# Extra matmuls of identities ahead of some of the turns of probabilities in a fused two-layer kernel

## The diff under test

`filled(g)` gives a number of products of identities for each step: one each in steps 0, 1 and 2 of batch 1; none in batches 0, 2 and 3; and in batches 4 to 7 two each in steps 0, 1 and 7 and one each in steps 4 and 6. That is 3 + 4 * 8 = 35 products. They are issued in `turns`, into bank 6, after the wait for the copy of the turn before (`turn_copied`) and ahead of the wait for the exponentials (`exp_done`); these two waits change places. Nothing reads what the products write: the turn that follows overwrites it.

```diff
+def filled(g):
+
+    b, m = g // TWOS, g % TWOS
+    if b == 1:
+        return 1 if m < 3 else 0
+    return 0 if b < CUT else 2 if m in (0, 1, TWOS - 1) else 1 if m in (4, 6) else 0
...
-        def fill(n):
+        def fill(n, to=None):
...
             for _ in range(n):
-                pe.matmul(bank[3][:].rearrange("p (i n) -> p i n", i=4), identb[:],
+                pe.matmul((bank[3] if to is None else to)[:].rearrange("p (i n) -> p i n", i=4), identb[:],
                           identb[:].rearrange("p (o n) -> p o n", o=1).to_broadcast([P, 4, P]), start=True, stop=True)
...
         def turns(g):
+            wait(pe, turn_copied, g)
+            fill(filled(g), bank[6])
             pe.wait_ge(exp_done, g + 1)
-            wait(pe, turn_copied, g)
```

## The program it belongs to

```python
xn = _layernorm(x, axis=-1)
...
scores = jnp.einsum('bqhd,bkhd->bhqk', Q, K)
scores = jnp.where(causal[None, None], scores, -jnp.inf)
attn = jax.nn.softmax(scores.astype(jnp.float32), axis=-1).astype(X.dtype)
out = jnp.einsum('bhqk,bkhd->bqhd', attn, V).reshape(B, S, D)
return out @ Wo.T + bo
```

## Where the time went without the edit

| what | value |
|---|---|
| median time of three runs | 1028.65 us |
| the profiled execution's own time | 1032.82 us |
| its span | 1031.1 us |
| TensorE (PE) busy | 976.0 us, 95% |
| VectorE (DVE) busy | 685.8 us, 67% |
| ScalarE (ACT) busy | 564.0 us, 55% |
| GpSimd (POOL) busy | 401.5 us, 39% |
| mean granted TensorE clock | 0.985 |
| TensorE idle ahead of the turns, ended by ACT's exponentials | 15.2 us of 16.5 us from 700 us on |

### Profiler output for the unedited kernel

How to read it: one execution, slowest core, us unless ns; L and a number is a source line. 1 busy time by engine, 2 the same in 40 slices (tenths; PEclk the granted TensorE clock), 3 DMA queues, 4 the chain that set the end, 5 groups by cost and what they waited for, 6 DMA issues and landing times. The chain is left out here.

```text
span 1031.1 us, 22916 instructions
## 1 busy us (share of the span) xinstructions
PE 976.0 (95%) x7996; PEld 818.7 (79%) x7996; DVE 685.8 (67%) x1606; ACT 564.0 (55%) x1328; POOL 401.5 (39%) x407
## 2 busy tenths in 40 slices
PE   4999999999999999999999999997979989999887
PEld 3888888888888888888888888876757679976664
DVE  6866655665665666656665666789587746668776
ACT  7545545544544554544554555447657846665543
POOL 6425223423432432423422333575435630036651
PEclk9999999999999999999999999999889999999889
DMA  6500100100100100010010000001101235532220
GB/s 214 218 1 1 53 1 1 52 0 0 51 0 0 50 0 0 0 51 0 0 51 0 0 1 2 1 26 58 63 16 47 78 111 181 181 124 83 82 83 21
DMA packets 29036, 49.05 MB, mean 48 GB/s; under 512 B 3293, under 2 KB 23773, under 8 KB 28893
## 3 DMA queue, kind: packets, MB, share of 16 engines
q1 hardware_dynamic: 25899, 39.81, 11.5%
q0 software_dynamic: 3072, 8.39, 2.6%
HBM read 34.43 MB, written 18.87 MB: 52 GB/s over the span
## 5 line engine op out<-in xcount | busy, mean ns | idle before, releaser
L494 POOL TENSOR_TENSOR gated_lo<-gated,gated_hi 128x512 fp32r<-128x512 f32 x63 | 81.7, 1297 | 344.9 <-ACT gated_hi L629 344.9
L725 DVE SCALAR_TENSOR_TENSOR gated<-th,two 128x512 f32<-128x512 f32 x64 | 44.0, 688 | 121.1 <-ACT sq L634 116.8
L742 DVE TENSOR_TENSOR acc<-bank,acc 128x512 f32<-128x512 f32 x128 | 88.1, 689 | 44.4 <-PE bank L1103 42.6
L951 PE MATMUL bank<-xn_hi,w_hi 128*128 128x512 f32 x254 | 107.4, 423 | 0.9 <-ACT q L584 0.9
L705 DVE TENSOR_TENSOR aw<-two,decay 128x256 f32<-128x256 f32 x256 | 106.5, 416 | 1.0 <-PE two L1023 1.0
L951 PE MATMUL bank<-xn_lo,w_hi 128*128 128x512 f32 x254 | 100.6, 396 | 0.0
L951 PE MATMUL bank<-xn_hi,w_lo 128*128 128x512 f32 x254 | 100.4, 395 | 0.0
L1042 PE MATMUL two<-aw,v 128*64 128x256 f32 (+1 forms) x1024 | 97.3, 332 | 0.0
L712 DVE TENSOR_TENSOR q_lo<-q,q_hi 128x512 fp32r<-128x512 f32 x64 | 51.0, 797 | 67.5 <-ACT q_hi L588 67.5
L1042 PEld LDWEIGHTS two<-aw,v 128*64 128x64 f32 x1024 | 63.4, 136 | 27.2 <-DVE aw L706 0.2
L2068 ACT ACTIVATE prob<-two,nmax 128x256 f32<-128x256 f32 x128 | 60.9, 475 | 43.7 <-DVE nmax L1727 43.5
(11 more groups left out here) (288 smaller groups left out, 2885.0 us busy)
## 6 DMA issues: line engine op xcount, KB each, us to landing
w_stage<-in_w SPq DMA_DIRECT2D x16, 640.5 KB, 4.9
parts<-xs SPq DMA_DIRECT2D x28, 256.0 KB, 2.2
wqkv<-rows SPq DMA_DIRECT2D x20, 256.0 KB, 2.9
raw<-in_w SPq DMA_DIRECT2D x4, 768.0 KB, 4.7
x<-in_x SPq DMA_DIRECT2D x4, 512.0 KB, 6.0
yg<-parts SPq DMA_DIRECT2D x8, 256.0 KB, 2.8
out<-xo SPq DMA_DIRECT2D x7, 256.0 KB, 2.2
wqkv<-in_wqkv SPq DMA_DIRECT2D x1, 776.0 KB, 9.4
```

The source lines that it names most:

```text
L494: pool.tensor_tensor(gated_lo[:, s % 2, :], gated[:], gated_hi[:, s % 2, :].bitcast(F32), ALU.subtract).then_inc(gated_split, 1)
L742: dve.tensor_tensor(part, out[:], part, ALU.add).then_inc(acc_done, 1)
L951: last = pe.matmul(out, a[:, i, c, cols], b[:, c, toks], start=(c == 0 and a is w_hi and b is xn_hi), stop=(c == CH - 1 and a is w_lo))
```

## Expected

TensorE was taken to set the pace of the attention steps, VectorE close behind. About 4 us paid for products against 5.6 us of clock given back made about 2 us faster than 1028.65 us: 1026.5 us, range 1020 to 1032.5 us.

## On the chip

The kernel needs nearly the same time, 0.42% more.

The changed kernel takes 1037.59 us (median of 21 executions, 1034.6 to 1044.94) against 1033.62 us of the kernel before (21 executions beside it, 1028.42 to 1037.81): a ratio of 1.0042, 95% interval 1.0024 to 1.0061. It is slower by 0.4%, some 4 us.

The account below looks back on a forecast made before the run.

Parts of the forecast that it names:

- The products' cost: 35 products in TensorE's stream, about 0.25 us each, 8.8 us unhidden; some 12 hide in gaps, about 4 us paid.
- The slow stretch of batch 6: Two steps of batch 6, 968.36 to 979.96 us: 11.6 us falls to batch 7's 8.0 us, giving back 3.6 us.
- The slow stretch of batch 7: The batch 7 step from 996.56 to 1001.59 us and what follows it may give 2 us more.
- The other side that it named: Two products fill 0.5 us of a 1.7 us gap, perhaps too little; clock falls anyway, about 4 us paid, 1033 us.

## Afterwards

### Why the prediction was wrong: the clock came back, the time did not

It forecast 1026.5 us, with a range of 1020 to 1032.5 us: about 2 us faster, within 1% (its terms, 4 us paid and 5.6 us given back, make 1.6 us). The kernel took 1037.59 us and became 0.42% slower, some 4 us. Within 1% was right, the direction was not. Of the 11 us between 1026.5 and 1037.59 us, 5 us lie in the starting figure: 1028.65 us was the median of three executions, and over 21 the kernel before took 1033.62 us. The other 6 us are the 2 us that were forecast as a gain and the 4 us that were lost.

**The main cause.** What the clock was to give back, GpSimd's queue took. In the last two batches TensorE, once it is at full clock, runs into work that GpSimd has not yet done. In batch 7 it needs the inverse sums of batch 6, which GpSimd copies across columns (the spread). On GpSimd's queue this spread of 0.76 us stands behind one addition and four gathers that start some 1.25 us apart, none of which it needs, so the turn of these sums on TensorE can't begin earlier, however fast TensorE is. In the changed kernel's trace TensorE reached it early, stood idle for 2.93 us (0.32 us before), and its granted clock then fell to 1.2 GHz for the next 6 to 7 us, in steps where nothing else was waited for. With only that spread put ahead of the addition and the gathers, the changed kernel's trace kept the same times to 0.1 us over the 42 us up to this place and was 6.2 us ahead two steps later; its ratio to the kernel before became 0.9989 (0.996 to 1.0017) instead of 1.0042 (1.0024 to 1.0061). The wait and the fall behind it thus cost the changed kernel 0.53%, 5.5 us, against 0.34% of noise. With one more piece moved ahead, a sum of pairs of the experts' rows for batch 6, it became 0.9949 (0.993 to 0.9967): faster than the kernel before, with all 35 products in place. The kernel without products and with both pieces moved took 1.002 (0.9987 to 1.0053), so it is GpSimd's order that decides whether the change loses or gains (with the caveat under what stays open).

**The products' cost, forecast at 4 us (8.8 us if nothing were hidden).** It was too high, and not the main reason. Over a stretch at full clock 13 products of 0.23 us and the exchanged waits cost 0.72 us together, an estimate of 1.9 us for all 35 at that rate. The prediction put the exchange at nothing; with the exchange alone the same stretch took 36.95 us, against 36.63 us before and 37.35 us with products, so 0.3 of the 0.72 us belong to the exchange. With ten *more* products, put into the wait for the spread, the ratio was 1.0029 (1.0004 to 1.0055) and not above 1.0042.

**The slow stretch of batch 6, forecast to give back 3.6 us.** The mechanism was right: two products in a gap that shrank from 1.69 to 0.80 us, and the clock stayed at 2.4 GHz. It did so in the traces of all five kernels with products in this gap; in the five without, it fell in three, so part of what came back in this pair of traces is luck of the execution. The two steps went from 11.60 to 6.87 us, 4.7 us and more than forecast, since the 8.0 us of batch 7 that the forecast took for full clock were in part at half (their first turn took 1.44 us). But the step behind them went from 4.00 to 5.93 us: VectorE waited 3.33 us for the pair sum of GpSimd, which stood behind gathers too, and in VectorE's own queue the instruction that TensorE's next projection needs stood behind that wait. 2.8 us were left. With the pair sum moved ahead, that step took 4.22 us.

```profile
978.24 0.69 DVE L1895 TENSOR_TENSOR yg<-yg 128x512 f32<-128x512 f32 x1 [3.33 <-POOL yg L1599]
```

**The slow stretch of batch 7, forecast to give back 2 us.** This is the step that failed. It took a stretch at half clock for time lost on TensorE. Before, that stretch lay over GpSimd's gathers: TensorE was slow, but it arrived only 0.32 us before GpSimd let it go on. With the gap ahead filled, step 0 became shorter, from 5.03 to 3.21 us, and the next two longer, from 8.0 to 13.1 us: 3.3 us lost instead of 2 us gained. The two slow stretches that were to give back 5.6 us gave nothing in this pair of traces (2.8 us gained, 3.3 us lost). To read what a slow stretch is worth, one has to ask what would have ended the next wait had it been fast; here GpSimd's rows from 997.54 to 1004.47 us of the kernel before said it, and the prediction did not use them.

**The other side that it named** was that two products are too few and the clock falls all the same. Its 1033 us was the loss of 4 us that came, but not for that reason: the gaps with products held. The clock fell behind a wait with no products in it. With ten products in that wait the clock held, and the step behind took 4.54 us instead of 7.24 us, while the wait itself stayed.

The trace of one execution shows one placing of the slow stretches, and they differ from one execution to the next: the kernel before took 1028.7 us at a mean clock of 0.985 and 1042 us at 0.975. The Trainium skill, "TensorE: Matmul & The Clock Gate", section "What's actually happening", has the gate watch activity on a beat of its own that does not start with the kernel. The traces agree as far as they go: in two kernels without products, which differ only in the order of two waits, the slow stretch in batch 7 began at 996 us in one, and in the other there were two, with a wait of 1.57 us for the spread between them.

**What stays open.** How often the kernel before meets the same wait is not known; moving the spread alone gained 0.23% there (0.9977, 0.9957 to 0.9996), against 0.53% with products, and that difference alone is within the intervals. The 0.12% between the two kernels in that order is of the size of the products' and the exchange's own cost, but it is not clear of zero. With both pieces moved the kernel with products is 0.71% ahead of the one without, but the trace of the latter holds a sum on VectorE that took 4.10 us instead of 0.68 us; with its 3.2 us taken off every execution, 0.40% are left, just clear of the intervals (0.38%). The exchange of the two waits alone was timed at 1.003 (0.9992 to 1.0067), which excludes neither no cost nor the whole loss; by the traces an estimate of 1 to 1.9 us of the 4 us is its.

### What to carry to other kernels

A stretch at half clock costs only what the engine would not have waited for anyway: here 0.32 us of waiting behind a slow stretch became 2.93 us once it ran fast. Before filling gaps to hold the clock, look at which queue lets the next step go, and put first on that queue what the others wait for; here a better order turned a loss of 0.42% into a gain of 0.51%. And a gap that is filled moves the idle time to the next wait on the way: that one has to be removed, or filled too, or the clock falls there.

### What the runs showed of the hardware that was not expected

- The granted clock fell in the changed kernel behind 2.93 us of waiting, and held in the same place behind a wait that ten products of an identity left only 0.79 us of. With two such products in gaps of batches 6 and 7 it held there in all five traces; in the five without, it fell in batch 7 in all and in batch 6 in three. So in these traces products that nothing reads kept the clock up.
- A sum of VectorE over 128x512 with both inputs in SBUF took 4.10 us, from 962.85 to 966.95 us, while GpSimd ran three pieces back to back from 962.78 to 966.40 us; its median was 0.68 us. The Trainium skill, "SBUF — State Buffer", section "Who interferes with whom", says that a VectorE instruction with two SBUF inputs contends with a GpSimd instruction that reads SBUF, and that the port pair they share is an exclusive lock. The one trace agrees: the sum ended 0.55 us after GpSimd's last piece, about its own length.
